# Turned queries and keys from the other half of the rows on GpSimd

### What does this kernel compute?

```python
x1, x2 = jnp.split(x, 2, axis=-1)            # in apply_rope, per head
rot = jnp.concatenate([-x2, x1], axis=-1)
return x * c + rot * s
...
scores = jnp.einsum('bhsd,bhtd->bhst', q, k) / math.sqrt(float(DH))
mask = jnp.tril(jnp.ones((S, S), dtype=scores.dtype))
scores = scores * mask
scores = jnp.where(scores == 0.0, -jnp.inf, scores)
attn = jax.nn.softmax(scores, axis=-1)
out = jnp.einsum('bhst,bhtd->bhsd', attn, v)
...
x = _layernorm(x + attention(x, qkv, wo))    # qkv, rope and the lines above, then @ wo.T
x = _layernorm(x + ffn(x))                   # (silu(x @ wg.T) * (x @ wu.T)) @ wd.T
```

### What was edited?

The six turned products of chunks 1 to 3 and their copies are left out. GpSimd makes the product of the turned tensor with sine by reading the other half of the partitions of `raw[:, n]`, one instruction for each half, and then adds where it subtracted: each half now meets the other half's sine row, which has the opposite sign. This comes first in the rotation, before the product with cosine, which overwrites its input; a drain stands ahead of it. All places of woven work are set anew. Chunk 0 is as it was.

```diff
-SECOND_AT = [0, 1.5, 3.5, 3.5, 14]
-EARLY_AT = [8, 17.5, 19, 23.5]
-PREPARE_AT = [[18.5, 22, 24, 24, 24.5, 26.5, 33, 1.3],
-              [58, 61, 62, 62.5, 62.5, 68, 78, 3]]
-FFN_WEIGHTS_AT = [34, 23.5, 36]
-FINISH_AT = [[19, 24, 32.5, 32.5, 32.5, 38.5, 38.5, 40.5, 47.5, 49, 51, 53.5, 53.5, 58, 59, 61.5, 61.5],
-             [10, 10, 10.5, 11.5, 11.5, 16, 21, 22.5, 25, 28, 30, 30, 33.5, 37, 37.5, 37.5, 37.5],
-             [30, 30, 37.5, 39, 42.5, 48, 48, 51.5, 52, 54, 54, 59.5, 59.5, 64, 66, 88.5, 88.5],
-             [88.5]]
+HALF_ROWS = P // 2
+SECOND_AT = [0, 1.5, 12]
+EARLY_AT = [11.5, 18, 28, 25.5]
+PREPARE_AT = [[17, 22.5, 31.5, 33.5, 35, 2.8],
+              [51.5, 61.5, 64, 66, 87, 1.8]]
+FFN_WEIGHTS_AT = [34, 33, 36.5]
+FINISH_AT = [[18, 22.5, 28.5, 33.5, 33.5, 39, 39, 49.5, 49.5, 50.5, 50.5, 52.5, 52.5, 59, 64.5, 64.5, 64.5],
+             [10, 10, 11, 11, 12, 18, 18.5, 21, 24, 24, 25.5, 31.5, 33, 37.5, 37.5, 38, 41],
+             [24, 32, 37.5, 39, 42.5, 47.5, 48, 51.5, 52, 53.5, 54, 59.5, 59.5, 63.5, 64.5, 80, 80],
+             [90]]
...
-        kinds = [("xT", c), ("q", c), ("q turned", c), ("k", c), ("k turned", c), ("v", c), ("check v", c)]
-        return list(zip(at, kinds)) + [(at[2] + at[7] * i, ("rotate", c, i // STEPS, i % STEPS)) for i in range(2 * STEPS)]
+        kinds = [("xT", c), ("q", c), ("k", c), ("v", c), ("check v", c)]
+        return list(zip(at, kinds)) + [(at[1] + at[5] * i, ("rotate", c, i // STEPS, i % STEPS)) for i in range(2 * STEPS)]
...
-    second = list(zip(SECOND_AT, [("q", 1), ("q turned", 1), ("k", 1), ("k turned", 1), ("v", 1)]))
+    second = list(zip(SECOND_AT, [("q", 1), ("k", 1), ("v", 1)]))
...
+                    pool.drain()
+                    for to, of in ((slice(0, HALF_ROWS), slice(HALF_ROWS, P)), (slice(HALF_ROWS, P), slice(0, HALF_ROWS))):
+                        link(nc.gpsimd.tensor_tensor(raw[to, 2 + n], raw[of, n], sin_sb[of, cs], ALU.mult))
+                elif step == 1:
                     link(nc.gpsimd.tensor_tensor(raw[:, n], raw[:, n], cos_sb[:, cs], ALU.mult))
-                elif step == 1:
-                    pool.wait_ge(act_emptied, number(by_act, ("qk"[n] + " turned", c)))
-                    link(nc.gpsimd.tensor_tensor(raw[:, 2 + n], raw[:, 2 + n], sin_sb[:, cs], ALU.mult))
                 elif step == 2:
-                    link(nc.gpsimd.tensor_tensor(raw[:, n], raw[:, n], raw[:, 2 + n], ALU.subtract))
+                    link(nc.gpsimd.tensor_tensor(raw[:, n], raw[:, n], raw[:, 2 + n], ALU.add))
...
-                elif kind in ("q", "k", "q turned", "k turned") and it[1] > 0:
+                elif kind in ("q", "k") and it[1] > 0:
...
-                    nc.scalar.activation(raw[:, n + 2 * kind.endswith("turned")], home(it)[:],
-                                         ACT.Copy).then_inc(act_emptied, 1)
+                    nc.scalar.activation(raw[:, n], home(it)[:], ACT.Copy).then_inc(act_emptied, 1)
```

More of the change, by code:

```diff
@@ L180, in build @@
     by_act = [it for it in slotted if it[0] in ("xT", "v", "wo", "ffnw", "onT", "x1T", "gate", "up")
-              or (it[0] in ("q", "k", "q turned", "k turned") and it[1] > 0) or (it[0] == "stack" and it[1:] != (1, 0))]
+              or (it[0] in ("q", "k") and it[1] > 0) or (it[0] == "stack" and it[1:] != (1, 0))]
     by_dve = [("weights",), ("q", 0), ("q turned", 0), ("k", 0), ("k turned", 0), ("stack", 1, 0)]
```

### What did one profiled run look like?

How to read it: one execution, slowest core, us unless ns; L and a number is a source line. 1 busy time by engine, 2 the same in 40 slices (tenths; PEclk the granted TensorE clock), 3 DMA queues, 4 the chain that set the end, 5 groups by cost and what they waited for, 6 DMA issues and landing times.

```text
span 252.7 us, 4963 instructions
## 1 busy us (share of the span) xinstructions
PE 229.5 (91%) x1691; PEld 105.2 (42%) x1691; DVE 214.5 (85%) x436; ACT 195.9 (78%) x400; POOL 95.6 (38%) x110
## 2 busy tenths in 40 slices
PE   8899999999899999999997989999997999973781
PEld 3254455424433325424445443346432334532571
DVE  1357898989998988889999988999999799995575
ACT  2169999999899998799994899995798998851220
POOL 8927910264063255079700202551620635007102
PEclk9999999999979999999999999999999999999797
DMA  6935556403013500002745022000010000001001
GB/s 191 276 111 180 178 182 189 164 3 83 3 39 130 166 3 0 3 3 49 235 169 174 0 89 82 0 3 0 0 47 0 0 3 0 3 1 42 0 4 42
DMA packets 13626, 17.96 MB, mean 71 GB/s; under 512 B 928, under 2 KB 6432, under 8 KB 13600
## 3 DMA queue, kind: packets, MB, share of 16 engines
q1 hardware_dynamic: 13072, 17.37, 22.1%
q10 hardware_dynamic: 528, 0.26, 0.3%
HBM read 10.29 MB, written 7.34 MB: 70 GB/s over the span
## 4 chain that ended last, share of the span: by engine, by line
PE 46%; DVE 34%; ACT 11%; issue 6%; POOL 2%; POOLq 0%; ACTq 0%; DVEq 0%
PE slot L930 25%; DVE p_sb L775 25%; PE o_acc L930 14%; ACT p_sb L630 7%; PE side L930 3%; DVE st L813 2%; POOL y L542 1%; ACT y L648 1%; DVE y L806 1%; DVE mv L816 1%; ACT v_square L609 1%; POOL rstd L562 1%; DVE st L709 1%; PE slot L955 1%; DVE p_sb L753 1%
## 5 line engine op out<-in xcount | busy, mean ns | idle before, releaser
L775 DVE SCALAR_TENSOR_TENSOR p_sb<-slot,p_sb 128x512 f32<-128x512 f32 x244 | 152.1, 682 | 12.4 <-ACT p_sb L630 12.0
L630 ACT ACTIVATE p_sb<-slot 128x512 f32<-128x512 f32 x244 | 131.3, 622 | 10.3 <-PE slot L930 9.5
L930 PE MATMUL o_acc<-p_sb,vs 128*32 128x512 f32 (+3 forms) x768 | 77.5, 499 | 1.6 <-DVE p_sb L775 1.3
L930 PE MATMUL slot<-qs,ks 32*128 32x512 f32 (+3 forms) x328 | 57.0, 410 | 2.8 <-DVE p_sb L775 1.5
L930 PEld LDWEIGHTS slot<-qs,ks 32*128 32x128 f32 x328 | 27.3, 183 | 44.4 <-issue 30.1
L775 DVE SCALAR_TENSOR_TENSOR p_sb<-side,p_sb 128x512 f32<-128x512 f32 x44 | 30.0, 682 | 2.5 <-ACT p_sb L630 2.5
L630 ACT ACTIVATE p_sb<-side 128x512 f32<-128x512 f32 x44 | 27.4, 624 | 3.0 <-PE side L930 1.5
L930 PEld LDWEIGHTS o_acc<-p_sb,vs 128*32 128x32 f32 x768 | 17.7, 108 | 24.4 <-issue 17.4
L930 PE MATMUL side<-qs,ks 32*128 32x512 f32 (+3 forms) x56 | 21.9, 424 | 0.8 <-DVE p_sb L775 0.7
L930 PE MATMUL slot<-x1T,ffT 128*128 128x512 f32 (+1 forms) x44 | 21.1, 587 | 0.0
L548 POOL TENSOR_SCALAR eg<-eg 128x512 f32<-128x512 f32 x9 | 5.6, 620 | 39.7 <-ACT gu L661 39.6
(11 more groups left out here) (129 smaller groups left out, 243.2 us busy)
## 6 DMA issues: line engine op xcount, KB each, us to landing
k_terms_dram<-parts SPq DMA_DIRECT2D x16, 256.0 KB
qs<-q_terms_dram SPq DMA_DIRECT2D x14, 256.0 KB, 4.0
ks<-k_terms_dram SPq DMA_DIRECT2D x14, 256.0 KB, 3.7
q_terms_dram<-parts SPq DMA_DIRECT2D x8, 256.0 KB
x_sb<-in_L_attn_x_dram SPq DMA_DIRECT2D x3, 256.0 KB, 6.8
out_dram<-y SPq DMA_DIRECT2D x3, 256.0 KB, 2.3
cos_sb<-in_cos_dram SPq DMA_DIRECT2D x2, 256.0 KB, 4.8
sin_sb<-in_sin_dram SPq DMA_DIRECT2D x2, 256.0 KB, 5.4
```

The source lines that it names most:

```text
L630: nc.scalar.activation(p_sb[:, u % NP], home(it), ACT.Exp, scale=SCORE_SCALE).then_inc(exp_done, 1)
L775: nc.vector.scalar_tensor_tensor(out=e, in0=home(it), scalar=0.0, in1=e, op0=ALU.not_equal, op1=ALU.mult).then_inc(zeros_masked, 1)
L930: return nc.tensor.matmul(o, lhsT, rhs, start=start, stop=stop, **kw)
```

### What were the times without the change?

| | |
|---|---|
| profiled execution | 254.39 us |
| its span | 252.7 us |
| TensorE (PE) busy | 229.5 us, 91% |
| VectorE (DVE) busy | 214.5 us, 85% |
| ScalarE (ACT) busy | 195.9 us, 78% |
| GpSimd (POOL) busy | 95.6 us, 38% |
| chain that ended last | PE 46%, DVE 34%, ACT 11%, issue 6%, POOL 2% |

### What happened to the run time?

Faster: a run takes 1.3% less time than it did.

The changed kernel took 250.34 us (median of 6 runs, 249.13 to 253.32); the kernel before, run beside it, 252.50 us (6 runs, 251.96 to 255.67). The ratio is 0.9867, 95% interval 0.9819 to 0.9915: faster by 1.3%, about 3.4 us. The profile's stretches at a lower clock are read with care.

The account below looks back on a forecast made before the run. TensorE was taken as the limit while queries and keys of chunks 1 to 3 are made. Of about 7.1 us removed, VectorE's idle time lets 4.2 us come back: 253.4 - 4.2 = 249.2 us, range 245.5 to 252.8.

Parts of the forecast that it names:

- The new places of woven work: More gain than forecast was called possible if the new places fill VectorE better outside the four stretches too; no size given.
- TensorE bounds the kernel before while queries and keys are made: Chunks 1 to 3: TensorE is the limit, busy 9.90 to 10.00 in the four 10 us stretches shown.
- The size of the removed TensorE work: Six turned products of chunks 1 to 3, six eighths of 9.5 us for 32 half-wide matmuls: about 7.1 us.
- ScalarE's copies: Six ScalarE copies of 630 ns were listed as removed, 3.8 us, but not counted in the 4.2 us gain.
- what might hold the gain back: ScalarE, near full at 50 to 60 us, could make the gain less, since only its own copies come off there.
- VectorE sets the pace: Once TensorE gives back VectorE's idle time in four 10 us stretches, VectorE, still masking 288 score tiles, becomes the limit.
- the cap: Gain limited to VectorE's idle time in the four stretches, 4.25 us, taken as 4.2 of the 7.1 us removed.
- The way to slower: GpSimd's longer chains deliver rotated tensors late; 2.6 us added to chunk 1, exposed, gain lost: 256 us; slower by over 2%: 0.06.
- The price: GpSimd's added operation per turned tensor, if half the partitions take as long: 6 x 1.28 = 7.7 us.

### Why was the prediction right?

The forecast was 249.2 us, 4.2 us off 253.4, in a range of 245.5 to 252.8. Measured were 250.34 us and a ratio of 0.9867 (0.9819 to 0.9915) to a kernel before that took 252.50 us beside it: a gain of about 3.4 us by the ratio.

**The main cause is the work taken out, the six turned products first.** Put back alone, unread and uncopied, they cost 2.4% (255.12 us, ratio 1.0107). That this is TensorE's time (6.4 us) and not the six places in the ring of PSUM banks is likely, since TensorE's waits for those banks grew no longer, but not shown. The new places of woven work are not the cause: the new rotation with every step at its old place took 250.16 us (0.9873), and the old rotation at the new places 256.05 us (1.0103). The gain lies in the first batch of 144 score tiles, where the products were: from the first mask to the denominators of chunk 1 it took 114.6 us before and 111.5 in the new rotation at the old places. It is not the clock's: at the same mean granted clock of 0.98 the kernel before took 252.0 to 253.9 us in 14 executions, the changed one 249.1 and 249.2 us in two.

**That TensorE bounds the kernel before while queries and keys are made** held, as far as it was tested. It was read from TensorE busy 9.90 to 10.00 of 10 us while the others were at 7.55 to 9.62. The chain of waits agrees: TensorE's products had 55% of it from 16 to 132 us before. What the products cost when put back fits it as well, with the open point on the ring.

**The size of the removed TensorE work was a little high.** 7.1 us were worked out from 28 half-wide matmuls at a mean of 672 ns, with four more taken as missing from the trace; the products put back show 6.4 us at 618 ns. Four of chunk 0's eight half-wide matmuls were slow in the profile before (see the last section), which raised that mean. And no record was missing: the other four stand in a row of their own, for the seventh bank of the ring.

```profile
L930 PE MATMUL side<-xT,wT 128*64 128x512 f32 x4 | 1.1, 618 | 0.0
```

**ScalarE's copies had no term in the sum, and should have had one.** ScalarE was mentioned only as what might hold the gain back. Six copies put back alone cost 1.3% (252.47 us, ratio 0.9995). Yet products and copies put back together cost no more than the products: such prices can't be added.

**"VectorE sets the pace" once TensorE gives back its time: this step failed.** The forecast capped the gain at 4.25 us, VectorE's idle time in four stretches of 10 us. That this came near the measured 3.4 us is in part luck: from 20 to 120 us VectorE was idle for 8.57 us in all, so the cap hung on which stretches were counted, and little of the products' work fell into the last of the four (the last product ran from 109.8 to 110.9 us). VectorE did grow fuller in the four (from 8.64 to 9.18 of 10 us, to 9.58 to 9.83) and, in the new rotation at the old places, over the 100 us (93.83 against 91.43). But with 3.7 us of masks taken from VectorE the changed kernel took 249.43 us (0.9844 against 0.9867), a difference within the interval. With 2.6 us of TensorE taken too it was 249.05 us (0.9832), with the 2.6 us alone 249.98, and with 3.4 us of ScalarE alone 250.41. No single engine was found to hold the changed kernel; gains of up to about 2.4 us can't be excluded. The chain of waits shows TensorE and VectorE sharing it: the mask's share of the first batch was 23% before, 36% after the change, 41% with TensorE relieved further and 27% with VectorE relieved. This is a weak sign, for the new rotation at the old places, as fast as the changed kernel, has 27% with no relief at all. What each relief of 2.6 to 3.7 us is lost to stays open.

**The way to slower, rotated tensors too late because of GpSimd, didn't happen.** The price was right: an operation on 64 partitions takes 1278 ns, as long as one on 128 (1281), so GpSimd has 7.7 us more. But with that time taken out again the kernel took 251.16 us (0.9862), no faster. The Trainium skill's GPSIMD Engine Reference, section 3.1, counts the cost of an elementwise operation in cycles per element and per core. If each core goes through its own partitions' elements, half the partitions save nothing; the trace agrees with 1278 against 1281 ns.

### What carries over to other kernels?

Where three engines are each busy over nine tenths of a stretch, work taken off them pays only in part, here 3.4 us for 6.4 us of TensorE and 3.7 us of ScalarE; after that 2.6 to 3.7 us off any one of the three gave nothing that could be measured. An engine off the path (here GpSimd at 38%) can take work over at a poor price: its 7.7 us more cost nothing that could be measured. The chain of waits is a poor judge alone: its shares moved with the places while the time stayed. And a change that comes with new places is judged by running each without the other: here the places were worth nothing.

### What was not expected of the hardware?

The clock fell in other places from trace to trace of nearly the same program. In the changed kernel TensorE was busy 0.60 of the 2 us from 70 to 72, with the fall in them, and ran at a granted clock near 0.50, the lower level of 1.2 GHz, until nearly 78 us. With 2.6 us of TensorE and 3.7 us of VectorE taken out of the changed kernel, the same gap was not followed by a fall. Stretches of 2 us, of the changed kernel and then of that one (columns as in the other tables of stretches):

```profile
68.00:70.00 2.00, 1.80 (x12) 0.52 (x10) 2.00 (x5) 2.00 (x6) 1.77 (x2) 1.00 0.24 36
70.00:72.00 2.00, 0.60 (x6) 0.40 (x3) 1.08 (x2) 2.00 (x6) 1.92 (x2) 0.75 0.35 108
72.00:74.00 2.00, 2.00 (x16) 1.04 (x18) 1.29 (x2) 1.36 (x3) 1.85 (x3) 0.50 0.01 4
74.00:76.00 2.00, 2.00 (x12) 0.34 (x16) 1.67 (x3) 1.77 (x4) 1.43 (x2) 0.50 0.18 23
76.00:78.00 2.00, 2.00 (x16) 0.93 (x20) 1.23 (x3) 1.05 (x3) 0.00 (x0) 0.55 0.47 141
```

```profile
70.00:72.00 2.00, 0.60 (x6) 0.28 (x3) 0.94 (x2) 2.00 (x7) 1.92 (x2) 1.00 0.37 112
72.00:74.00 2.00, 2.00 (x20) 0.72 (x18) 1.64 (x3) 2.00 (x6) 1.85 (x3) 1.00 0.01 4
74.00:76.00 2.00, 2.00 (x24) 1.06 (x20) 2.00 (x4) 1.93 (x5) 1.58 (x2) 1.00 0.14 19
```

From 72 to 76 us the slower one made 28 matmuls and 5 masks, the other 44 and 7. The Trainium skill's TensorE: Matmul & The Clock Gate, Part 1, has the gate pass full rate or half and follow how busy TensorE has been; the stretches of 0.50 and 1.00 agree with the two levels. In the kernel before the clock fell near there too, right after 2 us in which TensorE was busy throughout:

```profile
70.00:72.00 2.00, 2.00 (x13) 0.69 (x13) 2.00 (x4) 1.76 (x5) 1.84 (x4) 1.00 0.03 8
72.00:74.00 2.00, 2.00 (x9) 0.20 (x8) 2.00 (x4) 2.00 (x6) 1.76 (x2) 0.51 0.10 16
```

So the gap alone doesn't tell where the clock falls. A lower clock may take part of the gain back; that wasn't tried by itself.

The profile of the kernel before had its first products at a lower speed. The twelve matmuls of chunk 0 (min, median and max ns), before and after:

```profile
L930 PE MATMUL slot<-xT,wT x12: 592/792/1193, 7.1 to 12.4; 128*64 128x512 f32 x8, 128*128 128x512 f32 x4
```

```profile
L931 PE MATMUL slot<-xT,wT x12: 592/618/697, 7.1 to 10.7; 128*64 128x512 f32 x8, 128*128 128x512 f32 x4
```

The tables of stretches give a clock of 1.00 for this time in both, but the trace of the kernel before has no record of the clock ahead of 10.6 us, where the first one, of 1.00, begins; that of the changed kernel begins at 6.1 us, ahead of its products. The matmuls before 10 us are the slow ones:

```profile
L930 PE MATMUL slot<-xT,wT x4: 1061/1112/1193, 7.1 to 9.1; 128*128 128x512 f32 x2, 128*64 128x512 f32 x2
```

From 10.8 us on they take 592 to 697 ns. So these matmuls ran at nearly half speed until the first record of the full clock, which fits the lower level of 1.2 GHz, though no record covers it. The products end 1.7 us later, and all that follows starts later. It is not the change's doing, since it comes and goes: of the profiles of the changed kernel's variants, the one with a single GpSimd product has it too (first record at 10.7 us, median 816 ns); in the others the first record stands between 4.0 and 6.9 us, and the matmuls are fast. It alone would have made the gain in the two profiles 1.7 us too large.
